# Four-layer attention and expert block on one core: projections and expert section rebuilt, expert weights split on GpSimd during the second attention

## What was changed

1. Projections: the context comes from the host laid out with features on partitions (`ctx_t`) and the three weights of a layer as one array already in the order of the tiles; TensorE no longer transposes context or weights. q and k have PSUM banks of their own; context, its parts, v, and the q and k parts have two SBUF buffers each. q and k are stored with both parts in one DMA for each sequence, two instead of four. In layer 0 the permutation of q's tokens is made by the transposes of x (they write PSUM permuted) instead of by the copy to f16. The loads of the position tables are spread between steps 0 to 6.
2. Second attention: the ten sets of expert weights (also laid out by the host) are loaded in 8 pieces, and GpSimd scales and splits them in 12 passes of 680 columns in each of the 8 iterations (of 16 rounds). The masked scores are written straight to the buffers of the weights, and the exponential works in place.
3. Experts: no weight preparation. Norm, logits, exponential and ranking run in a pipeline of 8 steps of 512 tokens; the jobs start after the last logits, places and the jobs' experts are worked out behind jobs 1 and 2. 18 shared jobs stand ahead of the 39 routed ones, 14 behind. The low parts of the hidden values move from GpSimd to VectorE; GpSimd only scatters and gathers.

```diff
+            XT, KB, QB, VB = 0, 2, 4, 6
...
-                    for hh in range(2):
-                        for i in (HI, LO):
-                            sp.dma_start(q1_t[i][:, hh, bass.ds(2 * s, 2), :],
-                                         t["qs"][i][:, hh, :].rearrange("p (b s) -> p b s", b=2)
-                                         ).then_inc(q_stored, 16)
+                    for b in range(2):
+                        sp.dma_start(q_parts[2 * s + b].rearrange("i (t p) s -> p (i t) s", p=P),
+                                     t["qs"][s % 2][:, :, :, b * S:(b + 1) * S].rearrange("p i t s -> p (i t) s")
+                                     ).then_inc(q_stored[s % 2], 16)
...
-                            elif biased:
-                                out_, in_ = dst[:, hh, :], src
-                                if dst is high:
-                                    out_ = out_.rearrange("p (b i g) -> p b g i", b=2, g=GN)
-                                    in_ = in_.rearrange("p (b g i) -> p b g i", b=2, g=GN)
+                            if biased:
+
+                                half = psum[:, XT + kt, j // 2 * S:(j // 2 + 1) * S].rearrange("p (i g) -> p g i", i=IN)
+                                out_ = half[:, j % 2 * (P // IN):(j % 2 + 1) * (P // IN), :]
...
+                def high_context(s):
+                    act.wait_ge(ctx_loaded[s % 2], 16 * (s // 2 + 1))
+                    if s >= 2:
+                        act.wait_ge(k_ps, s - 1)
+                    nc.scalar.copy(t["ct"][s % 2][HI][:, :, :], t["cin"][s % 2][:, :, :]).then_inc(ct_hi, 1)
...
+                for s in range(NS):
+                    low_part(q_hi, s, t["qo"], t["qs"], q_out)
+                    values(s)
+                    if s + 1 < NS:
+                        low_x(s + 1)
+                    if s + 2 < NS:
+                        norm(s + 2)
+                    if s + 1 < NS:
+                        low_context(s + 1)
+                    low_part(k_hi, s, t["ko"], t["ks"], k_out)
...
+        def expert_weights(stack):
...
+            def split(pool, it, n_):
+                i = n_ % 16
+                if i >= 12:
+                    return
+                g, j = it + n_ // 16, i // 3
+                raw = t["xw_raw"][:, j * XC:(j + 1) * XC]
+                hi, lo = (w[:, bass.ds(g * (n // XG) + j * XC, XC)] for w in t["xw"])
+                if i % 3 == 0:
+                    pool.wait_ge(xw_loaded, 16 * g + 16)
+                    nc.gpsimd.tensor_tensor(raw, raw, t["xw_up"][:, :].broadcast_to((P, XC)), ALU.mult).then_inc(xw_split, 1)
+                elif i % 3 == 1:
+                    wait_apart(pool, xw_split, 12 * g + i)
+                    nc.gpsimd.tensor_copy(hi, raw).then_inc(xw_split, 1)
+                else:
+                    pool.wait_ge(xw_split, 12 * g + i)
+                    nc.gpsimd.tensor_tensor(lo, raw, hi, ALU.subtract).then_inc(xw_split, 1)
...
-                rounds(pool, [(1, low_v), (1, widen), (4, low_heads)])
+                rounds(pool, [(1, low_v), (1, widen), (4, low_heads), (2, lambda it, n: xw_split(pool, it, n))])
...
                 def maxima(it, n):
-                    if n >= 2:
-                        dve.wait_ge(exp_done, it * NB2 + n - 1)
+
                     wait_apart(dve, s_ps, it * NB2 + n + 3)
...
-            jobs = [("shared", 0, c) for c in range(CH)] + [("routed", 0, j) for j in range(NJ)] + \
-                   [("shared", 1, c) for c in range(CH)]
+            MID = 2
+            jobs = [("shared", 0, c) for c in range(CH)] + [("shared", 1, c) for c in range(MID)] + \
+                   [("routed", 0, j) for j in range(NJ)] + [("shared", 1, c) for c in range(MID, CH)]
...
-                for n, (kind, half, c) in enumerate(jobs):
-                    if kind == "shared" and half == 0:
-                        for i in range(2):
-                            scatter(2 * c + i)
-                    low_parts(n)
-                    if kind == "shared" and half == 1 and c >= 2:
-                        if c == 2:
-                            for i in range(2):
-                                pool.wait_ge(y_stored[i], 16 * ((NJ + 1 - i) // 2))
-                        gather(c - 2)
-                for c in range(CH - 2, CH):
+                for t_ in range(NT):
+                    scatter(t_)
+                for i in range(2):
+                    pool.wait_ge(y_stored[i], 16 * ((NJ + 1 - i) // 2))
+                for c in range(CH):
                     gather(c)
...
+                norm(0)
+                norm(1)
                 dve.wait_ge(tri_set, 2)
+                for s in range(NS):
+                    shifted(s)
+                    if s + 2 < NS:
+                        norm(s + 2)
+                    ranked(s)
...
+                gate_weights()
                 for n in range(len(jobs)):
                     gated(n)
+                    low_parts(n)
+                    if n == 1:
+                        places()
+                    if n == 2:
+                        job_experts()
```

More of the change, by code:

```diff
@@ L45 @@
 A_UP = 1024.0
+NX = 10
+XW = 2176
 def tokens(ap):
@@ L190, in alloc @@
                     t[name] = sb(f"{name}{n}", shape, stack=stack)
-                for name, shape in (("w", [P, 3, KT, D]), ("xt", [P, KT, SC]), ("ct", [P, KT, SC])):
+                for name, shape in (("w", [P, 3, KT, D]), ("xt", [P, KT, SC])):
                     t[name] = [sb(f"{name}{n}_{i}", shape, F16, stack=stack) for i in (HI, LO)]
+                t["cin"] = [sb(f"cin{n}_{i}", [P, KT, SC], stack=stack) for i in range(2)]
+                t["ct"] = [[sb(f"ct{n}_{i}_{part}", [P, KT, SC], F16, stack=stack) for part in (HI, LO)] for i in range(2)]
@@ L193, in alloc @@
+                t["vo"] = [sb(f"vo{n}_{i}", [P, TS, D], stack=stack) for i in range(2)]
+                t["qs"] = [sb(f"q_parts{n}_{i}", [P, 2, 2, SC], F16, stack=stack) for i in range(2)]
+                t["ks"] = [sb(f"k_parts{n}_{i}", [P, 2, 2, SC], F16, stack=stack) for i in range(2)]
                 if biased:
@@ L267, in tensor, with first_stored, feature_major @@
+            def first_stored(sp):
+                sp.wait_ge(q_stored[0], 32)
+                sp.wait_ge(k_stored[0], 32)
+                sp.wait_ge(v_stored[0], 16)
             def tensor(pe, t):
-                def feature_major(which, src):
+                def feature_major(which, src, b0):
                     for hh in range(2):
@@ L286, in tensor, with transposes @@
-                pe.wait_ge(w_sb_done, 1)
-                def transposes(n):
-                    pe.wait_ge(xn_ready, n)
+                def transposes(s):
+                    pe.wait_ge(xn_ready, s + 1)
                     for kt in range(KT):
                         for j in range(TS):
-                            ins = nc.tensor.transpose(psum[:, kt, j * P:(j + 1) * P],
-                                                      t["xn"][:, j, kt * P:(kt + 1) * P], ident[:, :])
-                    ins.then_inc(xt_ps, 1)
[L296 to L301, removed]
@@ new lines, in transposes @@
+                            ins = nc.tensor.transpose(out_, t["xn"][:, j, kt * P:(kt + 1) * P], ident[:, :])
+                    ins.then_inc(xt_ps, 1)
+                transposes(0)
+                pe.wait_ge(w_lo, 1)
+                for s in range(NS):
+                    ct = t["ct"][s % 2]
+                    pe.wait_ge(xt_lo, s + 1)
+                    if s >= 1:
+                        pe.wait_ge(q_hi, s)
+                    feature_major(0, t["xt"], QB).then_inc(q_ps, 1)
+                    pe.wait_ge(ct_lo, s + 1)
+                    if s >= 1:
+                        pe.wait_ge(v_out, s)
@@ new lines, in vector_first, with vector, norm, low_x @@
+            def vector_first(dve, t):
+                dve.wait_ge(w_hi, 1)
+                nc.vector.scalar_tensor_tensor(t["w"][LO][:, :, :, :], t["w_raw"][:, :, :, :], W_UP,
+                                               t["w"][HI][:, :, :, :], ALU.mult, ALU.subtract).then_inc(w_lo, 1)
+            def vector(dve, t):
+                def norm(s):
+                    if s >= 1:
+                        dve.wait_ge(xt_ps, s)
+                    for j in range(TS):
+                        i = s * TS + j
+                        ins = nc.vector.tensor_scalar(t["xn"][:, j, :], x_sb[:, i, :], mv[:, i, 0:1], rstd[:, i:i + 1],
+                                                      ALU.subtract, ALU.mult)
+                    ins.then_inc(xn_ready, 1)
+                def low_x(s):
+                    dve.wait_ge(xt_hi, s + 1)
+                    nc.vector.tensor_tensor(t["xt"][LO][:, :, :], psum[:, XT:XT + 2, :], t["xt"][HI][:, :, :],
+                                            ALU.subtract).then_inc(xt_lo, 1)
+                def low_context(s):
+                    dve.wait_ge(ct_hi, s + 1)
```

(97 more changed lines are left out.)

672 lines of the change are left out of this document (265 added, 407 removed).

## The program it belongs to

```python
# 16 sequences of 256 tokens, 256 features, 16 heads of 16
x = x + relative_attention(layernorm(x), ctx, ctx)   # q, k, v = layernorm(x) @ Wq + bq, ctx @ Wk + bk, ctx @ Wv + bv
x = x + quantised_ffn(layernorm(x))
x = x + masked_attention(ctx, ctx, layernorm(x))     # V = ctx @ Wv.T, K = ctx @ Wk.T, Q = layernorm(x) @ Wq.T
# experts, with x_flat = layernorm(x) of 4096 tokens; 8 experts, 2 per token, I = 352
logits = x_flat @ gate_w.T
scores = softmax(logits); in_topk = one-hot of the two highest; w = scores * in_topk
gu = einsum('nh,eih->nei', x_flat, experts_gate_up); g, u = gu[..., :I], gu[..., I:]
expert_out = einsum('nei,ehi->neh', silu(g) * u, experts_down)
out = einsum('neh,ne->nh', expert_out, w)
shared = silu(x_flat @ shared_gate_w.T) * (x_flat @ shared_up_w.T) @ shared_down_w.T     # 704 = 2 x 352
return x + out + sigmoid(x_flat @ shared_expert_gate_w.T) * shared
```

## Where the time went without the edit

| | |
|---|---|
| median of 3 runs | 2576.81 us (2576.5 to 2580.59) |
| the profiled execution's own time | 2582.1 us |
| its span | 2580.3 us |
| busy: PE, DVE, ACT, POOL | 1966.8, 1639.2, 1327.1, 809.7 us |
| granted TensorE clock, mean of the span | 0.899 of full speed |

### Profiler output for the unedited kernel

One profiled execution on the slowest core, in us unless ns is written; L12 is line 12 of the kernel. 1 busy time (PEld: TensorE's weight loads), 2 busy tenths in 40 slices (PEclk: granted clock), 3 DMA queues, 4 the chain that ended last, 5 costly groups with the idle time before them and its releaser, 6 DMA issues.

```text
span 2580.3 us, 75399 instructions
## 1 busy us (share of the span) xinstructions
PE 1966.8 (76%) x28615; PEld 1521.0 (59%) x28615; DVE 1639.2 (64%) x3935; ACT 1327.1 (51%) x3412; POOL 809.7 (31%) x651
## 2 busy tenths in 40 slices
PE   2264789888988956866775758788785849899995
PEld 1133678777877844322264435555553847799984
DVE  6165678777877847486776559989897442233344
ACT  2264456555655633485642459999994312233331
POOL 2001445444534550054700001111111328433367
PEclk9686899999999977988987979999998679999998
DMA  3343222222222114000002452322321324244455
GB/s 117 107 123 100 73 48 46 46 47 49 45 47 47 32 29 149 0 0 0 0 0 61 154 106 34 44 37 33 48 33 51 118 51 119 76 91 91 91 109 153
DMA packets 357182, 168.31 MB, mean 65 GB/s; under 512 B 198199, under 2 KB 352065, under 8 KB 356929
## 3 DMA queue, kind: packets, MB, share of 16 engines
q1 hardware_dynamic: 349004, 147.54, 25.2%
q0 software_dynamic: 6144, 16.79, 2.3%
q10 hardware_dynamic: 1780, 0.17, 0.1%
HBM read 82.82 MB, written 62.46 MB: 56 GB/s over the span
## 4 chain that ended last, share of the span: by engine, by line
PE 41%; issue 15%; POOL 13%; DVE 13%; ACT 11%; DMA 3%; SPq 3%; DVEq 1%; POOLq 1%; ACTq 0%
PE psum L2035 7%; PE psum L784 5%; PE psum L768 5%; ACT weights L1190 4%; PE psum L796 3%; PE psum L2047 3%; PE psum L273 3%; PE psum L1425 3%; PE psum L1481 3%; POOL xs_dr L1929 2%; PE psum L826 2%; POOL job_yg L1938 2%; POOL fw_raw L1404 2%; POOL xh L1946 2%; POOL gated L1396 2%
## 5 line engine op out<-in xcount | busy, mean ns | idle before, releaser
L719 POOL TENSOR_TENSOR weights<-weights,recip 128x1024 f32<-128x1024 f32 x128 | 242.7, 1896 | 357.5 <-DVE recip L908 357.5
L872 ACT ACTIVATE weights_t<-psum 128x512 f16<-128x512 f32 x256 | 139.8, 595 | 277.0 <-PE psum L796 277.0
L1190 ACT ACTIVATE weights<-masked_scores,negmax 128x256 f32<-128x256 f32 x512 | 253.8, 505 | 22.9 <-DVE negmax L1237 22.9
L862 ACT ACTIVATE weights<-psum,negmax 128x256 f32<-128x256 f32 x512 | 236.6, 487 | 26.3 <-DVE negmax L902 26.3
L902 DVE TENSOR_REDUCE negmax<-psum 128x4 f32<-128x1024 f32 x128 | 156.5, 1223 | 124.8 <-PE psum L784 124.8
L1121 PE MATMUL psum<-ident,weights 128*128 128x128 f32 x1024 | 158.7, 289 | 56.6 <-DVE weights_t L1249 55.3
L768 PE MATMUL psum<-k_pairs,q_blocks 96*32 96x256 f16 x4096 | 153.9, 292 | 56.7 <-issue 44.0
L1231 DVE CUSTOM_DVE_ANT_0 masked_scores<-psum,mask_kept 128x256 f32<-128x256 f32 x512 | 185.4, 418 | 11.5 <-PE psum L1111 10.7
L1425 PE MATMUL psum<-xq_t,wu_t 128*128 x576 | 141.9, 403 | 64.2 <-DVE amax_new L1681 48.3
L2035 PE MATMUL psum<-job_xt,xwg 128*128 128x256 f16 (+1 forms) x1278 | 177.0, 275 | 18.0 <-DMA job_xt<-x_parts 10.0
L1946 POOL TENSOR_TENSOR xh<-xh,xh 128x512 f16<-128x512 f32 (+1 forms) x142 | 128.6, 915 | 187.8 <-ACT xh L2092 186.6
(11 more groups left out here) (293 smaller groups left out, 4334.5 us busy)
## 6 DMA issues: line engine op xcount, KB each, us to landing
xs_dr<-zeros SPq DMA_DIRECT2D x6, 1664.0 KB, 14.7
y_dr<-job_y SPq DMA_DIRECT2D x39, 256.0 KB, 2.5
cin<-in_ctx SPq DMA_DIRECT2D x18, 512.0 KB, 4.0
q_dr<-q_part SPq DMA_DIRECT2D x64, 128.0 KB, 1.9
v_dr<-vo SPq DMA_DIRECT2D x16, 512.0 KB, 2.9
k_dr<-k_part SPq DMA_DIRECT2D x64, 128.0 KB, 1.9
v_b<-v_dr SPq DMA_DIRECT2D x32, 256.0 KB, 3.2
q_blocks<-q_dr SPq DMA_DIRECT2D x96, 64.0 KB, 2.3
```

Of the source, the lines that this page charges most:

```text
L719: nc.gpsimd.tensor_tensor(t["w"][n % NW][:, :, :], t["w"][n % NW][:, :, :], t["recip"][:, n % 2, :].unsqueeze(2).broadcast_to((P, GC, S)), ...
L862: ins = nc.scalar.activation(t["w"][n % NW][:, g, :], psum[:, (n % 2) * 2 + g // 2, (g % 2) * S:(g % 2 + 1) * S], ACT.Exp, bias=t["negmax" ...
L1190: ins = nc.scalar.activation(t["w"][n % NW][:, g, :], src, ACT.Exp, bias=t["negmax"][:, n % 2, g:g + 1], accum_out=t["sums"][bb][:, g, col ...
```

## Timing with the edit

Faster: a run takes 7.3% less time than it did.

The changed kernel takes 2387.93 us (median of 4 runs, 2386.18 to 2391.86) against 2576.65 us before: a ratio of 0.9267, 95% interval 0.9251 to 0.9283, or 189 us less. The profiled execution spans 2385.9 us.

What follows compares the result with a forecast made beforehand. The prediction saw no engine full in the three rebuilt stages, only loops of waits between engines. Its terms, 100 + 34 + 97 (experts) - 5 (second attention), gave 226 us less: 2350 us, range 2305 to 2405.

Steps and rivals of the forecast that it cites:

- the first projections: First projection stage: TensorE's own work sets the step, about 9.7 us instead of 17.1; about 100 us less.
- the router pipeline: Expert stage: new pipeline of norm, logits and small VectorE operations, estimated at 50 us.
- the end: End of the kernel: gathers freed of low parts shorten it by about 15 us.
- Second projections: Second projection stage: a step falls from 13.6 to about 9.2 us; 8 steps give 34 us.
- The step that failed: First projections: some 45 us of the stall at the table loads between steps 0 and 1 goes.
- The doubt voiced about bandwidth: First projections' caveat: stores and loads of 2 MB must move in under 10 us a step.
- Ahead of the first job: Experts: weight preparation and ranking fill 1993 to 2103.6 us; a 50 us pipeline replaces them, 58 us go.
- The jobs: Experts: first 16 jobs fall from 6.77 us towards 5.9, the routed switch costs about 10 us: 24 us less.
- Second attention: Second attention: GpSimd, 12% busy, gains 96 passes of 1.2 us, 117 us; at most 10 us lost.
- the rival forecast: Second attention: GpSimd's queue or memory traffic delays VectorE in 128 rounds, costing 256 us, about 2600 us; slower 0.02.

## Afterwards

### Why the prediction was right, and where its terms were not

The forecast was 2350 us, 2305 to 2405; the kernel took 2387.9 us. The direction and the main mechanism hold: 189 us went, mainly because waits between engines were taken out of three stages in which no engine was full; part is saved work, as transposes of context and weights are gone and TensorE's busy time is 58 us less in the projections and ahead of the first job. The traces put 82 us in the first projections, 35 in the second and 74 in the experts. With the two old projection stages put back into the changed kernel it took 2506.9 us, 0.9705 of before instead of 0.9267; the rest is the expert stage's. No run separates the parts of the new projections (banks, buffers, stores, transposes). The stretches add up: 82.3 + 34.6 + 49.7 + 32.2 less 0.7 and 8.1, and 4.4 us in stages that the change leaves alone, are the 194.4 us between the two traced spans. The forecast was 226 us; it was too high mostly in three terms, the first projections, the router pipeline and the end.

- **Second projections: mechanism right, the exact hit partly luck.** A step bound by TensorE instead of the context load and its transposes was forecast to save 34 us; it saved 34.6 us. Two errors cancel: steps were put at 9.2 us and take 8.67 instead of 13.57 us, and eight were counted where seven lie between the first and the last. Nor was the load always in line: in the last three steps of before it is not, and the step is as long, by transposes and by TensorE's wait of 2.25 us for ScalarE's copy of k out of banks shared with q.
- **First projections: mechanism right, 18 us too much.** About 100 us were forecast, as if the step became TensorE-bound (9.7 us) and 45 us of the stall behind the table loads went. It saved 82.3 us. The step that failed took issues that are spread out for issues that are gone: SyncE still makes them, in order, some 38 us for the tables, and context loads stand behind them; ScalarE waited 28.3 us for contexts, 10.5 of them behind the first loads for the attention. With the tables issued by idle GpSimd, ahead of the steps, the stage ended 15.5 us sooner (kernel 0.9187 of before), which is 97.8 us less than before and nearly the whole forecast, with steps of 9.4 us until the attention's loads. The doubt voiced about bandwidth did not come true: 201 GB/s were moved in those steps, and a context load took 4.3 to 4.4 us with or without table issues ahead of it. The burst of 14 us of attention loads remained and cost a stall of 12.1 us.
- **Ahead of the first job: 58 us forecast, 49.7 us measured.** The new router pipeline was put at 50 us, an estimate without a row behind it, and its ends, 2103.6 less 1993 us, would have given 61 rather than 58 us; from the norm statistics to the first job it is 62.5 us. Its operations stand in a closed loop of 7.69 us a step: VectorE's first look at the logits and norm 2.5 us, TensorE's transposes 1.97 us and logits 3.42 us, at a granted clock of 0.50 of full speed, the 1.2 GHz level. Issuing the norm first took the step to only 7.13 us, as the norm then ran into GpSimd's subtraction and took 3.18 instead of 1.38 us, and VectorE became the limit.
- **The jobs: 24 us forecast, 32.2 us measured.** GpSimd paced the first 16 at 6.77 us and, with gathers and low parts together, also the last ones, at 6.8 us on average; with the low parts on VectorE jobs run at 5.90 us, and the 10 us at the switch to routed jobs are gone. Two shared jobs moved ahead of the routed ones just cover the scatters: the first routed job starts 0.4 us late, but 9.2 us late in the one run whose scatters took 92.8 instead of 85.6 us.
- **The end: 15 us less forecast, 8.1 us more measured.** This is the term with the wrong sign. Part of its gain sits in the jobs above, as the last twelve steps from job to job are 10.5 us shorter; with them the term is 2.4 us less instead of 15. GpSimd's gathers were taken as the limit; in the changed kernel each waits for VectorE, which frees a buffer only in its place between jobs, so one chunk goes per job and, with two jobs fewer behind the routed ones, four chunks are left when TensorE ends. With the addition one job earlier in VectorE's order the stretch from the first gather to the end took 98.0 instead of 101.9 us, so 3.9 us came back. Once TensorE has ended, GpSimd does set the pace: its last sixteen gathers follow each other at 1.25 us and fill 20 of the 26.4 us.
- **Second attention: nearly free, but not for the reason given.** GpSimd's idle time was taken as free, with a few microseconds lost. The stage's total is unchanged (480.0 against 479.3 us), and the 96 passes, with their loads, cost 3.6 us: without them 406.5 us pass between first and last heads, with them 410.1 us. The passes measured 1.32, 0.75 and 1.48 us, 1.2 us on average, as estimated. But 50 us more of such work stretched it to 432.7 us (kernel 0.9329 of before). So the rival forecast, GpSimd holding VectorE up by 2 us in every round, was right that idle time is not free and wrong in size and in mechanism: it named GpSimd's queue and memory traffic. What the traces show is that VectorE's negation of the maxima, with two SBUF inputs, stands still while GpSimd runs a pass: 4 columns took 1.45 us beside a subtraction of 1.47 us and 0.67 us beside an f16 copy of 0.75 us, each ending with the pass, instead of 0.16 us. The Trainium skill, page "SBUF — State Buffer", section "SBUF: two separate sides", says that the two engines' shared port pair goes to whichever starts first for the whole instruction, and that VectorE operations in a 2-port mode or with two SBUF inputs need it; these traces agree. VectorE's large operations here read PSUM and kept their times (417 ns against 418, 684 against 685), which is why the price is small: the negations took 28.9 us in all, against 20.8 us without the passes.

Hiding the split pays: moved behind the attention, where it stands in the open, the kernel took 2546.7 us, 0.9861 of before.

### What to carry to other kernels

When a burst of DMA issues stalls a stage, count the queue's issue time over the stage before calling it hidden: spreading helps only as far as the queue has gaps, and another engine's idle queue can take all of it. Idle time of GpSimd is cheap where VectorE reads PSUM, but look for the small SBUF-only operations of VectorE on the critical chain. A stage that turns around a loop of engines is priced by the loop, read from one operation to its next occurrence, and freeing one engine at the end of a kernel only shows who was waiting second.

### What the runs showed of the hardware

- Price of GpSimd beside VectorE: an operation of 128x4 with two SBUF inputs goes from 0.16 to 1.45 us during a two-input GpSimd pass of 1.47 us, and to 0.67 us during a one-input f16 copy of 0.75 us. A norm of four 128x256 f32 operations from SBUF, with a single tensor input, went from 1.38 to 3.18 us beside a GpSimd subtraction of 2.24 us, where one of the four took 2.21 instead of 0.41 us, so one tensor input does not keep an operation clear of it.
- Issue cost on SyncE's queue: eight table loads of 15.8 KB took 5.4 to 6.3 us to issue, 16 loads of 16 KB 7.81 us, so 0.5 to 0.8 us each; a context load of 512 KB took 0.5 to 0.6 us, so bytes do not set it.
- Most of GpSimd's gathers took 0.94 us, and the last of a chunk 1.60 us while VectorE worked on a job.
